# A decoder layer on one core: all five engines' orders placed anew, stacks fetched in parts, an adapter in two packed transfers

## The diff under test

The lists of all five engines are written anew; the same steps stand in them in another order. On SyncE, the key stack of a pair of planes (kst, twelve transfers) becomes three steps of four, the query stack (issued at nproj) four steps of three (qs), the self-attention stacks (issued at sscore3) three steps of two (ss). An adapter's weights, biases and the base bias are packed into two transfers instead of five, its down weights lie elsewhere in the late buffer, and the first four adapters wait for the last output product instead of the last scores. The waits in front of the first part of each stack are kept.

```diff
 ORDER = {
     "PE": """
-        M0 sscore0 smean sscore1 sscore2 M1 k0 sscore3 M2 v0 M3 k1 M4 W0 k2 svar S0 k3 M5 strans0 k4 O0 S1 M6 k5 M7 k6 M8
-        S2 strans1 M9 W1 sturn O1 sout0 strans2 M10 S3 sproj S4 O2 M11 O3 S5 k7 M12 sout1 W2 O4 strans3 M13 S6 O5 nturn S7
-        v1 M14 O6 S8 S9 O7 M15 nproj O8 S10 v2 W3 S11 O9 v3 sout2 S12 sout3 O10 O11 S13 v4 S14 ttrans O12 v5 S15 O13 tproj
+        M0 smean sscore0 sscore1 sscore2 M1 k0 M2 v0 M3 sscore3 k1 M4 W0 k2 svar S0 k3 M5 strans0 k4 O0 S1 M6 k5 M7 k6 M8
+        S2 strans1 O1 W1 M9 sturn strans2 sout0 M10 S3 sproj S4 O2 S5 O3 M11 k7 M12 sout1 W2 strans3 O4 O5 S6 M13 nturn S7
+        v1 M14 O6 S8 S9 M15 O7 nproj O8 S10 v2 O9 S11 W3 v3 sout2 S12 O10 sout3 O11 S13 v4 S14 O12 ttrans v5 S15 O13 tproj
         O14 O15
     """.split(),
     "ACT": """
-        c0 sdev c1 k0 sexp0 sexp1 v0 k1 W0 c2 c3 k2 svar S0 sexp2 k3 c4 strans0 c5 k4 S1 k5 k6 S2 strans1 sturn W1 strans2
-        S3 sexp3 S4 sln S5 k7 W2 strans3 S6 S7 nturn v1 S8 S9 nproj S10 v2 c6 S11 W3 v3 S12 S13 v4 S14 ttrans c7 S15 v5
+        c0 k0 sdev c1 sexp0 sexp1 v0 sexp2 k1 c2 W0 c3 k2 svar S0 k3 strans0 c4 sexp3 c5 k4 S1 k5 k6 S2 strans1 sturn W1
+        strans2 S3 S4 sln S5 k7 W2 strans3 S6 nturn S7 v1 S8 S9 nproj S10 v2 S11 c6 W3 v3 S12 S13 c7 v4 S14 ttrans S15 v5
     """.split(),
     "DVE": """
-        M0 smean sscore0 M1 sscore1 smax0 smax1 M2 tnorm0 sscore2 M3 k0 X0 sscore3 sdev v0 k1 smax2 svar M4 k2 smax3 snew
-        M5 k3 strans0 M6 sgate k4 M7 k5 X1 M8 k6 M9 strans1 sturn strans2 M10 sout0 sproj M11 snt X2 O3 M12 k7 sout1
-        strans3 M13 nturn M14 v1 O7 M15 tnorm1 nproj X3 v2 sout2 v3 sout3 O11 v4 ssum ttrans v5 tproj O15
+        M0 smean M1 sscore0 sscore1 smax0 smax1 M2 k0 sscore2 M3 smax2 X0 sdev v0 sscore3 k1 tnorm0 svar M4 k2 snew smax3
+        M5 k3 strans0 M6 k4 sgate M7 k5 X1 M8 k6 M9 strans1 sturn M10 strans2 sout0 sproj M11 O3 X2 snt M12 k7 sout1
+        strans3 M13 nturn M14 v1 O7 M15 X3 tnorm1 nproj v2 sout2 v3 O11 sout3 v4 ssum ttrans v5 tproj O15
     """.split(),
     "POOL": """
-        sbias0 sbias1 c0 c1 sbias2 sbias3 c2 c3 S0 snew c4 S1 S2 c5 S3 S4 S5 S6 S7 S8 S9 tnorm1 S10 S11 c6 S12 sbv S13 S14
-        c7 S15 snt
+        c0 sbias0 sbias1 sbias2 c1 sbias3 c2 c3 S0 snew S1 c4 S2 S3 S4 S5 S6 S7 c5 S8 S9 S10 tnorm1 S11 c6 S12 S13 sbv c7
+        S14 S15 snt
     """.split(),
     "SP": """
-        c0 c1 sscore3 smean c2 c3 c4 kst0 c5 nproj sgate c6 c7 kst1 tproj sout3
+        c0 c1 smean c2 c3 ss0 ss1 kst0 kst1 c4 ss2 kst2 qs0 c5 qs1 qs2 sgate c6 qs3 c7 sout3 kst3 kst4 tproj kst5
     """.split(),
 }
...
 FIRST = {
     "ACT": """
-        gs0.0 c0.0 gn0.0 gn1.0 gt0.0 gs1.0 gw0.0 c1.0 gt1.0 gs2.0 gn2.0 gn3.0 gw1.0 c2.0 gt2.0 gn4.0 gt3.0 gn5.0 c3.0
-        gw2.0 gt4.0 gw3.0 gw4.0 gs3.0 gn6.0 gt5.0 c4.0 c5.0 gw5.0 gn7.0 gt6.0 H0.0 gw6.0 c6.0 gt7.0 gw7.0 gw8.0 H1.0 c7.0
...
+        gs0.0 c0.0 gn0.0 c1.0 gn1.0 gt0.0 gs1.0 gt1.0 gw0.0 gn2.0 gs2.0 c2.0 gn3.0 gt2.0 gw1.0 gt3.0 gn4.0 gw2.0 gn5.0
+        gt4.0 c3.0 gs3.0 gn6.0 c4.0 gt5.0 gw3.0 gn7.0 gw4.0 gt6.0 gw5.0 c5.0 gw6.0 H0.0 gt7.0 gw7.0 Vs0.0 c6.0 H1.0 gw8.0
...
     "SP": """
-        gx0.0 gc0.0 gx1.0 smean.0 gx2.0 gr0.0 gl0.0 c0.0 gl1.0 gl2.0 gx3.0 c1.0 gl3.0 gl4.0 gl5.0 c2.0 c3.0 gl6.0 gl7.0
-        c4.0 gl8.0 c5.0 gl9.0 Hs0.0 Hs1.0 c6.0 c7.0 Hs2.0 Vo0.0 gl10.0 gl11.0 c0.1 gl12.0 Hs3.0 Go0.0 go0.0 c1.1 Hs4.0
-        Go1.0 Hs5.0 Go2.0 Vo1.0 sscore3.0 gl13.0 gg0.0 Vo2.0 Go3.0 Hs6.0 gl14.0 c2.1 Vo3.0 Vo4.0 Go4.0 c3.1 sout3.0 Hs7.0
...
+        gx0.0 gc0.0 gx1.0 gl0.0 gx2.0 c0.0 smean.0 gl1.0 gl2.0 gx3.0 c1.0 gr0.0 c2.0 gl3.0 gl4.0 gl5.0 c3.0 c4.0 gl6.0
+        gl7.0 gl8.0 c5.0 gl9.0 Hs0.0 c6.0 Hs1.0 Vo0.0 gl10.0 gl11.0 Hs2.0 gl12.0 Hs3.0 c7.0 go0.0 c0.1 Vo1.0 Go0.0 c1.1
+        Go1.0 Go2.0 Hs4.0 gg0.0 ss0.0 ss1.0 ss2.0 Go3.0 gl13.0 Vo2.0 Vo3.0 c2.1 sout3.0 gl14.0 c3.1 Vo4.0 ss0.1 Go4.0 c4.1
...
 LAST = {
     "SP": """
-        l0.0 smean.7 xl.0 xl.1 xl.2 l1.0 xl.3 sgate.7 xl.4 kst0.7 nproj.7 kst1.7 l2.0 l3.0 l4.0 l5.0 l6.0 l7.0 l8.0 l9.0
-        ad.0 ad.1 tproj.5 ad.2 ad.3 ad.4 ad.5 ad.6 ad.7 up.0 up.1 up.2 up.3 up.4 tproj.6 tproj.7 up.5 up.6 up.7
+        smean.7 l0.0 xl.0 l1.0 sgate.7 l2.0 xl.1 xl.2 xl.3 kst0.7 kst1.7 kst2.7 qs0.7 qs1.7 xl.4 qs2.7 qs3.7 kst3.7 kst4.7
+        kst5.7 l3.0 l4.0 l5.0 l6.0 l7.0 l8.0 l9.0 ad.0 ad.1 ad.2 ad.3 ad.4 ad.5 ad.6 up.0 ad.7 up.1 up.2 tproj.5 tproj.6
+        up.3 tproj.7 up.4 up.5 up.6 up.7
     """.split(),
...
-NAD, ADAPTER_DMAS = 4, 5
+NAD, ADAPTER_DMAS = 4, 2
...
-        bdn = view(qst0, 1152, (R, NAD, 1), F32)
         k0 = view(late, 0, (P, H * SP_), F16)
-        wd32 = [view(k0, 6144 * k, (P, C, R), F32) for k in range(NAD)]
+
+        wd32 = [view(late, 45248 + 4 * (C * R + 1) * k, (P, C * R + 1), F32) for k in range(NAD)]
         wdn = [view(k0, 6144 * k + 1024, (P, 2, C, R), F16) for k in range(NAD)]
         wu32 = [view(k0, 6144 * k + 2048, (R2, E), F32) for k in range(NAD)]
         wup = [view(k0, 6144 * k + 4096, (R2, 2, E), F16) for k in range(NAD)]
         cst0 = cst.rearrange("p a b -> p (a b)")
+        down_of = lambda k: wd32[k][:, 0:C * R].rearrange("p (c r) -> p c r", c=C)
...
-            def key_stack(pair):
-
-                for g in range(3):
-                    for r in range(HPC):
-                        sp.dma_start(kst[HD * g:HD * (g + 1), 2 * HPC * pair + r:2 * HPC * (pair + 1):HPC, 0:S],
-                                     keys[HD * r:HD * (r + 1), 2 * pair:2 * pair + 2, KPLANES[g], :]).then_inc(s_kst[pair], 16)
-
-            def self_stacks(n):
+            def key_stack(pair, g):
+                for r in range(HPC):
+                    sp.dma_start(kst[HD * g:HD * (g + 1), 2 * HPC * pair + r:2 * HPC * (pair + 1):HPC, 0:S],
+                                 keys[HD * r:HD * (r + 1), 2 * pair:2 * pair + 2, KPLANES[g], :]).then_inc(s_kst[pair], 16)
+
+            def self_stack(n, g):
                 for i in range(2):
                     sp.wait_ge(a_qout[i], 16 * len(QK) // (2 if n < HALF else 1))
-                for g in range(3):
-                    for stack, src, planes, s in ((q1, d["q1"], QPLANES, s_self[0]), (k1, d["k1"], KPLANES, s_self[1])):
-                        sp.dma_start(stack[HD * g:HD * (g + 1), :, 0:T],
-                                     src[planes[g], :, bass.ds(n * T, T)].rearrange("(h w) t -> w h t", w=HD)).then_inc(s, 16)
+                for stack, src, planes, s in ((q1, d["q1"], QPLANES, s_self[0]), (k1, d["k1"], KPLANES, s_self[1])):
+                    sp.dma_start(stack[HD * g:HD * (g + 1), :, 0:T],
+                                 src[planes[g], :, bass.ds(n * T, T)].rearrange("(h w) t -> w h t", w=HD)).then_inc(s, 16)
 
...
                 elif task == "go":
 
                     sp.wait_ge(s_initd, 4)
-                    self_stacks(0)
+                    for g in range(3):
+                        self_stack(0, g)
                     self_values(0)
                 elif task == "gg":
 
                 elif task == "c":
                     context(NCX * n + arg + 2)
                 elif task == "kst":
+                    pair = arg // 3
                     if n == 0:
                         sp.wait_ge(s_init, 2)
-                    sp.wait_ge(s_klo, NKU * n + 2 * C * (arg + 1) // 2)
+                    sp.wait_ge(s_klo, NKU * n + C * (pair + 1))
                     if n >= 1:
-                        sp.wait_ge(st_ready, ST_AT["S", H // 2 * (arg + 1) - 1, n - 1] + 2)
-                    key_stack(arg)
-                elif task == "nproj":
+                        sp.wait_ge(st_ready, ST_AT["S", H // 2 * (pair + 1) - 1, n - 1] + 2)
+                    key_stack(pair, arg % 3)
+                elif task == "qs":
                     if n == 0:
                         sp.wait_ge(s_init, 4)
                     sp.wait_ge(s_q2lo, C * (n + 1))
-                    for r in range(HPC):
-                        for g in range(3):
-                            sp.dma_start(qst[HD * g:HD * (g + 1), n % 2, r:H:HPC, 0:T],
-                                         q2[HD * r:HD * (r + 1), QPLANES[g], :, :]).then_inc(s_qst[r], 16)
+                    for g in range(3):
+                        sp.dma_start(qst[HD * g:HD * (g + 1), n % 2, arg:H:HPC, 0:T],
+                                     q2[HD * arg:HD * (arg + 1), QPLANES[g], :, :]).then_inc(s_qst[arg], 16)
...
                     k = n % NAD
                     sp.wait_ge(s_sel, n // HALF + 1)
                     if n < NAD:
-                        sp.wait_ge(st_ready, ST_AT["S", H - 1, B - 1] + 2)
+
+                        sp.wait_ge(pv_done, H * B)
                     else:
                         sp.wait_ge(s_adlo, 2 * (n - NAD + 1))
                         sp.wait_ge(s_mid, 2 * (n - NAD) + 1)
                     a = sp.value_load(sel[0:1, n:n + 1], min_val=0, max_val=NA - 1)
-                    for dst, src in ((wd32[k], d["w"]["down"]), (wu32[k][0:R], d["w"]["up"]), (bdn[:, k], d["b_down"])):
```

(87 more changed lines are left out.)

85 lines of the change are left out of this document (21 added, 64 removed).

## What the kernel has to compute

```python
x = x + attn(layernorm(x), wq, ..., gamma, beta)          # 16 heads of 32, softmax(q k / sqrt(32) + decay), group norm, silu gate, wo
x = x + xattn(layernorm(x), ctx, ctx, Wq, ..., Wo)        # 16 heads of 32, 722 keys for each of 8 sequences
...
def ffn(x):                                               # x: 8 x 100 x 512
    base = x @ W_base + b_base
    h = relu(x @ W_enc[n] + b_enc[n])                     # for n in 8 coders, 512 -> 128
    losses[n] = mean((h @ W_dec[n] + b_dec[n] - x) ** 2)
    adp = connected_idx[argmin_n(losses)]                 # one adapter for each sequence
    mid = relu(x @ W_down[adp] + b_down[adp])             # 512 -> 64
    return base + mid @ W_up[adp] + b_up[adp]
```

## The kernel as it stood

| | before |
|---|---|
| measured, median of 3 | 742.02 us (738.89 to 742.75) |
| profiled execution, its own time | 739.0 us |
| its span | 737.2 us |
| TensorE matmuls (PE) | 663.7 us, 90% |
| VectorE (DVE) | 547.6 us, 74% |
| ScalarE (ACT) | 487.7 us, 66% |
| GpSimd (POOL) | 440.9 us, 60% |
| transfers | 73.43 MB, mean 100 GB/s |
| chain that ended last | PE 58%, DVE 15%, POOL 6%, SPq 6%, DMA 5%, ACT 4%, issue 5% |

### Profiler output for the unedited kernel

How to read it: one execution, slowest core, us unless ns; L and a number is a source line. 1 busy time by engine, 2 the same in 40 slices (tenths; PEclk the granted TensorE clock), 3 DMA queues, 4 the chain that set the end, 5 groups by cost and what they waited for, 6 DMA issues and landing times.

```text
span 737.2 us, 17715 instructions
## 1 busy us (share of the span) xinstructions
PE 663.7 (90%) x6421; PEld 415.0 (56%) x6421; DVE 547.6 (74%) x1033; ACT 487.7 (66%) x1236; POOL 440.9 (60%) x488
## 2 busy tenths in 40 slices
...
GB/s 210 220 169 216 171 203 162 111 113 51 106 184 14 81 126 94 32 92 151 27 82 131 88 36 84 137 12 86 132 80 77 89 90 30 87 1 23 38 30 118
DMA packets 82987, 73.43 MB, mean 100 GB/s; under 512 B 46101, under 2 KB 71957, under 8 KB 82902
## 3 DMA queue, kind: packets, MB, share of 16 engines
...
## 4 chain that ended last, share of the span: by engine, by line
PE 58%; DVE 15%; POOL 6%; SPq 6%; issue 5%; DMA 5%; ACT 4%; POOLq 0%; ACTq 0%; DVEq 0%
PE b_ps L67 43%; DVE b_mx L1145 4%; PE b_ps L1469 3%; DMA b_cst<-in_ctx 3%; PE b_ps L1485 2%; SPq L568 2%; PE b_ps L1497 2%; DVE b_wrow L1153 2%; SPq L560 2%; DMA b_late<-in_w_wq 2%; POOL b_late L724 2%; PE b_ps L1545 1%; POOL k_ch L780 1%; PE b_ps L1499 1%; PE b_ps L1522 1%
## 5 line engine op out<-in xcount | busy, mean ns | idle before, releaser
L724 POOL TENSOR_TENSOR b_late<-b_late 128x300 f16<-128x300 f32 x256 | 197.7, 796 | 118.1 <-ACT b_late L898 117.5
L67 PE MATMUL b_ps<-k_xWkv,k_ch 128*128 128x512 f16 (+1 forms) x576 | 132.2, 379 | 0.0
L67 PE MATMUL b_ps<-k_ch,k_xWkv 128*128 128x361 f16 x768 | 129.3, 318 | 0.1
L1145 DVE TENSOR_REDUCE b_mx<-b_ps 100x1 f32<-100x722 f32 x128 | 115.2, 900 | 18.4 <-PE b_ps L1469 17.4
L895 ACT ACTIVATE b_late<-b_ps 128x300 f32<-128x300 f32 x256 | 110.4, 431 | 18.4 <-PE b_ps L1485 15.7
L898 ACT ACTIVATE b_late<-b_ps 128x300 f16<-128x300 f32 x256 | 112.6, 440 | 3.0 <-PE b_ps L1497 2.1
L719 POOL TENSOR_TENSOR k_ch<-b_cst,k_ch 128x361 f16<-128x361 f32 x64 | 61.3, 962 | 78.9 <-ACT k_ch L861 78.9
L67 PEld LDWEIGHTS b_ps<-k_ch,k_xWkv 128*128 128x128 f16 x768 | 73.4, 98 | 42.4 <-DVE b_keys L1132 1.9
L67 PEld LDWEIGHTS b_ps<-k_xWkv,k_ch 128*128 128x128 f16 (+1 forms) x576 | 56.0, 101 | 56.8 <-issue 0.4
L1469 PE MATMUL b_ps<-b_late 96*128 96x361 f16 x256 | 61.6, 322 | 17.4 <-DVE b_mx L1145 17.2
L67 PE MATMUL b_ps<-b_late 128*128 128x400 f16 (+2 forms) x360 | 72.6, 357 | 0.0
...
## 6 DMA issues: line engine op xcount, KB each, us to landing
b_late<-b_keys SPq DMA_DIRECT2D x192, 90.2 KB, 2.2
...
b_late<-b_q SPq DMA_DIRECT2D x96, 25.0 KB, 1.9
...
```

Of the source, the lines that this page charges most:

```text
L67: mm = pe.matmul(out, stationary(a, c), moving(b, c), start=(start and i == 0), stop=(stop and i == len(steps) - 1))
L724: pool.tensor_tensor(pl[:, arg % 2, half, 0:T], p32[:, (2 * H * n + 2 * arg + t) % 3], ph[:, arg % 2, half, 0:T], ALU.subtract).then_inc(s ...
L1145: dve.tensor_reduce(mx[:, arg:arg + 1], ps[0:T, MX:MX + 2, 0:SH], AX.XY, ALU.max).then_inc(mx_done, 1)
```

## Expected

TensorE was taken to bound the kernel, its idle time being what can be won. From 742 us, 4 (start), 5 (middle) and 2 (end) were subtracted, giving 731 us, range 719 to 743 us.

## On the chip

New time over old: 0.9695, so faster.

The changed kernel takes 717.92 us (716.1 to 719.53, four executions) against 741.77 us (738.89 to 742.75, four executions): a ratio of 0.9695, 95% interval 0.9668 to 0.9722. It is 24 us faster, and the forecast range of 719 to 743 us missed it by 1 us at its lower end.

A forecast was written before the change was run, and what follows sets the result against it.

The forecast's parts named there:

- the end: Closing part, fifty us from 650 with 6.7 us idle: fewer transfers per adapter and the new order save 2 us.
- The middle: From 60 to 600 us: reordered steps and stacks in parts win a fifth of TensorE's 27 us idle time, 5 us.
- waits of order: Middle: TensorE's waits on row maxima (17.2 us) and their spreading (7.1 us) come from order of steps, not work.
- The start: First 60 us: first weight ahead of other loads, ScalarE's split no longer before the next statistics; 4 us counted.
- The other side: Eight sequences: orders fit durations the chip does not keep; 2 us more each on maxima, about 747 us; slower 0.16.

## Afterwards

### Why the prediction missed

**The main cause.** More than half of the gain comes from the repeated periods, where the new orders of the engines' steps and of the transfers together took idle time from TensorE. With only the repeated lists new, and the packed adapters, the kernel took 727.36 us against 739.73 (ratio 0.9817, 0.9786 to 0.9848), and TensorE's idle time from 100 to 600 us fell from 28.1 to 17.3 us. With only the closing lists new it took 732.04 us (0.9919), with only the opening lists 739.86 us (0.9998), and with only the packed adapters 739.26 us (0.9992). Multiplied, and with the adapters counted once, the four give 0.975; the whole change gave 0.9695 (0.9668 to 0.9722). The intervals of the single runs, 0.003 each way, add up to about as much as the difference, so whether the lists help each other is not settled by the times. The profiles show one such place, of about 2 us, which is told below with the end.

**The middle was the term that failed.** The prediction called the waits on the row maxima waits of order, and then counted only a fifth of the 27 us of idle time from 60 to 600 us, 5 us, on the ground that most of it was VectorE's pace. The repeated lists alone brought 13.5 us, and in the changed kernel TensorE's idle time from 100 to 600 us fell from 28.1 to 17.1 us. VectorE's reductions ran at 902 ns each, as at 900 ns before, and yet TensorE's waits on them fell from 17.2 to 10.0 us and those on the spread maxima from 7.1 to 1.4 us. The pace of a reduction was not the limit; what stood in front of it was, in two ways. One is the computing engines' own lists, VectorE's among them: with these new in the periods and the old transfers, the waits on the maxima were 10.6 us and those on the spread maxima 1.1 us. The other lies further back: with VectorE's list left as it was and only the repeated list of transfers new, the waits on the maxima still fell to 11.7 us (those on the spread maxima stayed, at 7.7 us). In the trace of the kernel before, ScalarE waits 1.94 us for a context load, VectorE then 1.38 us for ScalarE, and the reduction stands behind that step, so that TensorE waits 0.74 us. How many of the waits have this second origin was not counted.

**Transfers were rightly named and undersized.** The prediction said that stacks in parts let context loads go between them, and gave it no number of its own within the 5 us. In the kernel before, twelve issues of a key stack took 8.6 us and twelve of a query stack 8.7 us, and ScalarE waited 12.6 us for context loads from 100 to 600 us (17.6 us with the adapters alone changed); in the changed kernel 2.1 us. In the periods the transfer order alone gave 0.9917, the computing engines' orders alone 0.9871, and both 0.9817, less than the sum of the two (6.1, 9.5 and 13.5 us): it seems that each removes part of the same idle time. With all new lists but the old transfer order in the repeated and closing lists the kernel took 724.39 us (0.9804), so the engines' places carry most of the gain. But the new transfer order needs its parts: with every stack whole at the place of its first part the kernel took 737.23 us (0.996) and ScalarE waited 26.6 us for the loads; at the place of its last part 738.62 us (0.9983), with 9.3 us of waits for the query stack on TensorE. With whole stacks at their old places it was 0.9804, so against the best order of whole stacks that was tried the new order in parts is worth some 8 us, not 20. The prediction had treated the parts as one small item among several.

The Trainium skill, "DMA: Bandwidth & Descriptors", section "Issuing engines are not separate DMA queues", says that the time a sequencer needs to initiate a DMA "is usually small relative to the DMA itself". For these stacks this case's trace differs: one issue of a key stack stood 0.60 us in the chain beside a median of 2.2 us from issue to landing, and twelve of them held up the issue of the next load by 8.6 us. The measurement decides.

**The start was right as a mechanism, and by itself gave nothing that can be measured.** The prediction counted 4 us, as the first weight goes ahead of other loads and ScalarE's steps stand in a better order. Idle time in the first 60 us did fall by 3.2 us (24.0 to 20.8), and by 3.3 us with the opening lists alone. TensorE's waits for ScalarE's normalised rows fell from 21.7 to 12.9 us, of which new waits on VectorE took some back (2.2 to 5.2 us on its next rows). What the transfers and what ScalarE's order did here was not separated. But the kernel with the opening lists alone took 739.86 us (0.9967 to 1.0028), and 3.3 us would be 0.9955: its last sequence finished cross attention at 652.7 us, against 653.5 and 655.5 us in two kernels with all lists old, the kernel before and the one with packed adapters alone. The step that failed is that time won at the start reaches the end; which wait behind it took it back stays open. Whether the start's gain reaches the end with new periods behind it was not measured.

**The end moved for another reason.** The prediction gave 2 us to fewer transfers per adapter and the new order together, and that term was too small as well. Two transfers instead of five gave a ratio of 0.9992 (0.997 to 1.0014). The closing lists gave 0.9919, about 6 us: by the profile 4.4 us (6.4 us against the kernel with packed adapters alone) in what remains of the attention up to the last sequence's cross attention, and 2.9 us behind it. Behind the new periods they give more there: the old closing lists take 85.5 us behind new periods and 83.7 us behind the old ones, the new closing lists 80.8 us behind either. In the changed kernel the last sequence's cross attention ends at 633.5 instead of 653.5 us, and what follows takes 80.8 instead of 83.7 us, so 20.0 of the 22.9 us are won before that point.

**The other side did not come.** The strongest rival, that the new orders fit durations which the chip does not keep and end at about 747 us, would have shown as more waits on the maxima. They fell. Its mechanism exists, though, as the whole stacks show: with every stack whole, and else the new lists, of the 24 us only 2 or 3 were left.

The sum was 11 us of a measured 24: the direction was right, the amount less than half. Of the three terms the middle's was short by 8 us or more and the end's by 4, while the start's 4 us did not show.
